# Experts of a mixture-of-experts layer taken in pairs: inner rows as 128 and 48, the two rests side by side in TensorE's columns and rows

### Which function is being tuned?

```python
x = _layernorm(x + _L0_attn_ref(x, w_in, w_out))
# experts
router_logits = x @ gate_w.T
probs = jax.nn.softmax(router_logits, axis=-1)
topk_w, topk_idx = jax.lax.top_k(probs, K)
topk_w = topk_w / jnp.sum(topk_w, axis=-1, keepdims=True)
combine = jnp.sum(jax.nn.one_hot(topk_idx, E, dtype=x.dtype) * topk_w[..., None], axis=1)
h = jax.nn.silu(jnp.einsum('th,eih->tei', x, experts_w1))
y = jnp.einsum('tei,ehi->teh', h, experts_w2)
routed_out = jnp.einsum('teh,te->th', y, combine)
g, u = jnp.split(x @ shared_gate_up.T, 2, axis=-1)
shared_out = jax.nn.silu(g) * u @ shared_down.T
x = _layernorm(x + routed_out + shared_out)
```

### What was edited?

Two experts make one step. An expert's 176 inner rows are split as IA = 128 and IB = 48 in place of 88 and 88. The full parts of the two experts are separate matmuls over the whole array. The two rests of 48 lie in one tile: in `up` the first expert's rest goes to output partitions 0 to 47, the second's to 64 to 111 (ODD = 64), in the same 128 columns of the bank; in `down_` they are input rows 0 to 47 and 64 to 111, into two banks. `hT` becomes 384 columns for each pair. w1 is laid out on the host with both experts side by side (704 values a partition); w2 with the two full parts and a third block for the rests, 768 values on 128 partitions, zeros where neither rest lies. SP loads weights and rows by pair, the rings hold 8 pairs of weights and 4 pairs of rows, and `keep_x` and `silu` work by pair. `weigh_y`, `put_rows` and `look` remain by expert and by four. PE's order is `turn_x(s)`, `up(s-1)`, `down_(s-2)` over pairs. The `over` branch is changed in the same way.

```diff
-            for e in range(U, E):
-                sp.wait_ge(xt_ready, e - U + 1)
-                sp.wait_ge(found_ready, (e - U) // G + 1)
-                load_rows(e)
-                if e + U < E:
-                    sp.wait_ge(ymm_ready, e - U + 1)
-                    load_weights(e + U)
+            def load_weights(j):
+                sp.dma_start(w1r[:, j % WP, :], w1[j * P:(j + 1) * P, :]).then_inc(w_ready[j % WP], 16)
+                sp.dma_start(w2r[:, j % WP, :], w2[j * P:(j + 1) * P, :]).then_inc(w_ready[j % WP], 16)
+            def load_rows(j):
+                u = 2 * j % U
+                sp.dma_start(xg[:, u:u + 2, :], rows_dram[2 * j * P:2 * (j + 1) * P, :].rearrange("(n p) w -> p n w", p=P)
+                             ).then_inc(xg_ready[j % UP], 16)
+            for j in range(UP, E // 2):
+                sp.wait_ge(xt_ready, j - UP + 1)
+                sp.wait_ge(found_ready, (2 * (j - UP) + 1) // G + 1)
+                load_rows(j)
+                if j + WP - UP < E // 2:
+                    sp.wait_ge(ymm_ready, j - UP + 1)
+                    load_weights(j + WP - UP)
...
+            def silu(j):
+                act.wait_ge(h_ready, j + 1)
+                if j >= UP:
+                    act.wait_ge(ymm_ready, j - UP + 1)
+                nc.scalar.activation(hT[:, j % UP, 0:HP], bank[2 + j % 2][:, 0:HP], ACT.Silu).then_inc(silu_ready, 1)
...
+            for s in range(1, E // 2 + 2):
+                if s <= E // 2:
+                    silu(s - 1)
+                if s >= 2:
+                    weigh_y(2 * (s - 2))
+                    weigh_y(2 * (s - 2) + 1)
...
+            def up(j):
+                pe.wait_ge(w_ready[j % WP], 32 * (j // WP + 1))
+                if j >= 2:
+                    pe.wait_ge(silu_ready, j - 1)
...
+                pe.wait_ge(xt_copied, j + 1)
+                h = bank[2 + j % 2]
+                for i in range(2):
+                    for c in range(DC):
+                        w = (i * DC + c) * I
+                        mm(h[:, i * P:(i + 1) * P], w1r[:, j % WP, w:w + IA],
+                           xgT[:, j % UP, i * D + c * P:i * D + (c + 1) * P], start=(c == 0), stop=(c == DC - 1))
                 for c in range(DC):
+                    for i in range(2):
+                        w = (i * DC + c) * I
+                        last = mm(h[i * ODD:i * ODD + IB, 2 * P:3 * P], w1r[:, j % WP, w + IA:w + I],
+                                  xgT[:, j % UP, i * D + c * P:i * D + (c + 1) * P], start=(c == 0), stop=(c == DC - 1))
                 last.then_inc(h_ready, 1)
+            def down_(j):
+                if j >= 2:
+                    pe.wait_ge(y_copied, 2 * (j - 1))
+                pe.wait_ge(silu_ready, j + 1)
+                y = [bank[4 + 2 * (j % 2) + i][:, 0:D] for i in range(2)]
+                for i in range(2):
+                    mm(y[i], hT[:, j % UP, i * P:(i + 1) * P], w2r[:, j % WP, i * D:(i + 1) * D], start=True, stop=False)
+                for i in range(2):
+                    r = slice(i * ODD, i * ODD + IB)
+                    last = mm(y[i], hT[r, j % UP, 2 * P:3 * P], w2r[r, j % WP, 2 * D:3 * D], start=False, stop=True)
                 last.then_inc(ymm_ready, 1)
...
+            def keep_x(j):
+                if j >= UP:
+                    dve.wait_ge(h_ready, j - UP + 1)
+                dve.wait_ge(xt_ready, j + 1)
+                v.tensor_copy(xgT[:, j % UP, :], bank[j % 2][:, 0:2 * D]).then_inc(xt_copied, 1)
```

More of the change, by code:

```diff
@@ L35 @@
 U = 8
-WU = 16
+UP = U // 2
+WP = 8
+IA, IB = P, I - P
+ODD = 64
+HP = 2 * P + P
 G = 4
@@ L170, in build @@
         meta_ready = sem("meta_ready")
-        w_ready = [sem(f"w_ready{u}") for u in range(WU)]
-        xg_ready = [sem(f"xg_ready{u}") for u in range(U)]
+        w_ready = [sem(f"w_ready{u}") for u in range(WP)]
+        xg_ready = [sem(f"xg_ready{u}") for u in range(UP)]
         put = [sem(f"put{u}") for u in range(U)]
@@ L403, in weigh_y @@
                     act.wait_ge(put[e % U], 16 * (e // U))
[L404 to L405 removed]
+                act.wait_ge(ymm_ready, e // 2 + 1)
+                nc.scalar.activation(ysb[:, e % U, :], bank[4 + e % 4][:, 0:D], ACT.Copy,
                                      scale=wts[:, e:e + 1]).then_inc(y_copied, 1)
[L408 to L409 removed]
+            for s in range(1, E // 2 + 2):
+                if s <= E // 2:
                     silu(s - 1)
[L411 to L412 removed]
+                if s >= 2:
+                    weigh_y(2 * (s - 2))
+                    weigh_y(2 * (s - 2) + 1)
             act.wait_ge(meta_ready, 1)
@@ L416, in _ @@
             with act.If(over > 0):
[L417 to L420, removed]
+                with act.Fori(0, E // 2) as n:
+                    for i in range(2):
+                        for t in range(TT):
+                            act.wait_ge(over_h, 2 * TT * n + i * TT + t + 1)
+                            nc.scalar.activation(hT[:, 0, 0:HP], bank[2][:, 0:HP], ACT.Silu).then_inc(over_silu, 1)
             for t in range(TT):
@@ L617, in down_, with turn_x @@
[L617 to L623, removed]
+            def turn_x(j):
+                pe.wait_ge(xg_ready[j % UP], 16 * (j // UP + 1))
+                if j >= 2:
+                    pe.wait_ge(xt_copied, j - 1)
+                for i in range(2):
+                    for c in range(DC):
+                        last = tp(bank[j % 2][:, i * D + c * P:i * D + (c + 1) * P],
+                                  xg[:, (2 * j + i) % U, c * P:(c + 1) * P], ident)
+                last.then_inc(xt_ready, 1)
@@ L624, in down_ @@
                 last.then_inc(ymm_ready, 1)
-            for s in range(E + 3):
-                if s < E:
+            for s in range(E // 2 + 2):
+                if s < E // 2:
                     turn_x(s)
-                if 1 <= s <= E:
+                if 1 <= s <= E // 2:
                     up(s - 1)
-                if s >= 3:
-                    down_(s - 3)
+                if s >= 2:
+                    down_(s - 2)
             over = pe.value_load(meta[0:1, 0:1], min_val=0, max_val=1)
@@ L636, in _ @@
                 pe.wait_ge(y_copied, E)
-                with pe.Fori(0, E) as n:
+                with pe.Fori(0, E // 2) as n:
                     pe.wait_ge(over_loaded, 32 * n + 32)
-                    for t in range(TT):
-                        for half in range(2):
+                    for i in range(2):
+                        r = slice(i * ODD, i * ODD + IB)
+                        for t in range(TT):
                             for c in range(DC):
-                                last = mm(bank[2][0:IH, half * P:(half + 1) * P],
-                                          w1r[:, 0, c * I + half * IH:c * I + (half + 1) * IH],
+                                mm(bank[2][:, i * P:(i + 1) * P], w1r[:, 0, (i * DC + c) * I:(i * DC + c) * I + IA],
+                                   x1T[:, c, t * P:(t + 1) * P], start=(c == 0), stop=(c == DC - 1))
+                            for c in range(DC):
+                                last = mm(bank[2][r, 2 * P:3 * P], w1r[:, 0, (i * DC + c) * I + IA:(i * DC + c + 1) * I],
                                           x1T[:, c, t * P:(t + 1) * P], start=(c == 0), stop=(c == DC - 1))
[L645 to L651, removed]
+                            last.then_inc(over_h, 1)
+                            pe.wait_ge(over_silu, 2 * TT * n + i * TT + t + 1)
+                            pe.wait_ge(over_added, 2 * (TT + 1) * n + i * (TT + 1) + t + 1)
+                            mm(bank[6][:, 0:D], hT[:, 0, i * P:(i + 1) * P], w2r[:, 0, i * D:(i + 1) * D],
+                               start=True, stop=False)
+                            last = mm(bank[6][:, 0:D], hT[r, 0, 2 * P:3 * P], w2r[r, 0, 2 * D:3 * D],
+                                      start=False, stop=True)
+                            last.then_inc(over_ymm, 1)
         @block.vector
@@ L815, in look @@
                 u = g * G % U
-                for j in range(G):
-                    dve.wait_ge(xg_ready[u + j], 16 * (g * G // U + 1))
+                for j in range(G // 2):
+                    dve.wait_ge(xg_ready[u // 2 + j], 16 * (g * G // U + 1))
                 own = cst[:, C_OWN + g * G:C_OWN + (g + 1) * G]
@@ L826, in look @@
                 v.tensor_scalar(rid[:, g * G:(g + 1) * G], found[:], MISS, None, ALU.add).then_inc(found_ready, 1)
[L828 to L837, removed]
+            def keep_x(j):
[3 more added lines that the diff above has]
+                v.tensor_copy(xgT[:, j % UP, :], bank[j % 2][:, 0:2 * D]).then_inc(xt_copied, 1)
+            for j in range(E // 2):
+                keep_x(j)
+                if 2 * j % G == 0:
+                    look(2 * j // G)
             over_n = dve.value_load(meta[0:1, 0:1], min_val=0, max_val=1)
@@ L849, in _ @@
                 dve.wait_ge(over_zidx, 5)
[L850 to L855, removed]
```

(18 more changed lines are left out.)

56 lines of the change are left out of this document (17 added, 39 removed).

### What did one profiled run look like?

The page is one execution under the profiler, slowest core; times in us unless marked ns, Lnnn a source line. Parts: engine busy times, 40 slices in busy tenths (PEclk is TensorE's granted clock), DMA queues, the critical chain, the costliest instruction groups (busy, mean ns, idle before and its releaser), DMA issues.

```text
span 325.8 us, 4368 instructions
## 1 busy us (share of the span) xinstructions
PE 230.6 (71%) x1308; PEld 186.7 (57%) x1308; DVE 138.3 (42%) x441; ACT 99.1 (30%) x198; POOL 129.9 (40%) x129
## 2 busy tenths in 40 slices
PE   4999967373661736999999999798999899910000
PEld 3768856233231224457988899587888789900000
DVE  0349989791526101125232333232222343105996
ACT  1352755402223000101444444234333334420100
POOL 3013554877637771000444444334444445430000
PEclk9999999879575795999999999899999999965555
DMA  7999998853413335100999999989999961119851
GB/s 289 346 424 429 421 293 240 297 208 138 138 42 149 127 137 175 49 0 22 275 298 296 313 308 297 264 254 288 280 292 283 295 191 47 53 55 391 286 174 48
DMA packets 37193, 72.59 MB, mean 223 GB/s; under 512 B 5816, under 2 KB 24874, under 8 KB 36144
## 3 DMA queue, kind: packets, MB, share of 16 engines
q1 hardware_dynamic: 31216, 56.67, 53.2%
q0 software_dynamic: 5376, 14.56, 12.6%
q10 hardware_dynamic: 576, 1.05, 0.9%
HBM read 45.65 MB, written 28.70 MB: 228 GB/s over the span
## 4 chain that ended last, share of the span: by engine, by line
PE 50%; DVE 22%; issue 13%; DMA 10%; ACT 2%; another core or an unknown queue 1%; SPq 1%; POOL 0%; POOLq 0%; DVEq 0%; ACTq 0%
PE bank L612 15%; PE bank L622 14%; PE bank L434 7%; DMA xg<-slot_rows 6%; PE bank L540 4%; PE bank L600 3%; PE bank L525 3%; DVE w2r L867 2%; DVE mask L737 1%; DMA w2r<-part_rows 1%; DVE bst L872 1%; DVE base L870 1%; DVE base L869 1%; DVE w2r L868 1%
## 5 line engine op out<-in xcount | busy, mean ns | idle before, releaser
L299 POOL DMA_INDIRECT part_rows<-shared_mem,rid x64 | 62.3, 974 | 102.8 <-ACT shared_mem L405 61.8
L612 PE MATMUL bank<-shared_mem,w1r 128*88 128x128 f32 x512 | 67.5, 275 | 7.9 <-DVE shared_mem L832 4.0
L622 PE MATMUL bank<-w2r,shared_mem 88*128 88x256 f32 x256 | 66.5, 383 | 0.0
L612 PEld LDWEIGHTS bank<-shared_mem,w1r 128*88 128x88 f32 x512 | 59.2, 158 | 10.5 <-issue 10.5
L282 POOL DMA_INDIRECT slot_rows<-x,slot x48 | 48.1, 1003 | 26.6 <-issue 13.9
L832 DVE COPY shared_mem<-bank 128x256 f32<-128x256 f32 x64 | 26.4, 422 | 62.3 <-PE bank L600 51.6
L622 PEld LDWEIGHTS bank<-w2r,shared_mem 88*128 88x128 f32 x256 | 44.0, 192 | 3.8 <-ACT shared_mem L405 0.2
L405 ACT ACTIVATE shared_mem<-bank,wts 128x256 f32<-128x256 f32 x64 | 30.4, 474 | 37.3 <-PE bank L622 36.7
L434 PE MATMUL bank<-xT,win 128*128 128x256 f32 x160 | 37.9, 396 | 4.3 <-DMA xT<-x_t 4.3
L398 ACT ACTIVATE shared_mem<-bank 88x256 f32<-88x256 f32 x64 | 24.3, 380 | 54.2 <-PE bank L612 49.5
L434 PEld LDWEIGHTS bank<-xT,win 128*128 128x128 f32 x160 | 31.4, 199 | 9.9 <-DMA win<-w_in 4.3
(11 more groups left out here) (94 smaller groups left out, 205.8 us busy)
## 6 DMA issues: line engine op xcount, KB each, us to landing
w1r<-w SPq DMA_DIRECT2D x64, 176.0 KB
w2r<-w SPq DMA_DIRECT2D x64, 176.0 KB
slot_rows<-xg SPq DMA_DIRECT2D x1, 10752.0 KB, 36.0
xg<-slot_rows SPq DMA_DIRECT2D x64, 168.0 KB
w2r<-part_rows SPq DMA_DIRECT2D x8, 768.0 KB, 6.0
win<-w_in SPq DMA_DIRECT2D x5, 256.0 KB, 6.7
xT<-x_t ACTq DMA_DIRECT2D x4, 256.0 KB, 5.6
xtok<-x_tok SPq DMA_DIRECT2D x1, 1024.0 KB, 10.7
```

Source lines behind the costliest of these rows:

```text
L299: nc.gpsimd.indirect_dma_start(part_dram, bass.IndirectOffsetOnAxis(ap=rid[:, e:e + 1], axis=0), ysb[:, e % U, :], None, bounds_check=T * ...
L612: last = mm(bank[2 + e % 4][0:IH, half * P:(half + 1) * P], w1r[:, e % WU, c * I + half * IH:c * I + (half + 1) * IH], xgT[:, e % U, c * P ...
L622: last = mm(bank[6 + e % 2][:, 0:D], hT[0:IH, e % U, c * P:(c + 1) * P], w2r[0:IH, e % WU, c * D:(c + 1) * D], start=(c == 0), stop=(c == 1))
```

### What were the times without the change?

| what | value |
|---|---|
| median of three runs | 333.19 us (328.73 to 333.88) |
| the profiled execution | 327.67 us, its span 325.8 us |
| mean granted TensorE clock | 0.869 of full speed |
| PE busy | 230.6 us, 71% of the span, 1,308 matmul instructions |
| weight loads busy | 186.7 us, 57% |
| DVE, ACT, POOL busy | 138.3, 99.1 and 129.9 us |
| bytes moved | 72.59 MB, a mean of 223 GB/s |

### Faster or slower?

Run time went down by 5.4%.

The changed kernel takes 315.94 us (median of 313.14 to 318.33), the kernel before 332.69: a ratio of 0.946, with a 95% interval of 0.930 to 0.962. (Times in this document are medians of all runs, while ratios and intervals compare only the runs of the faster of two states, so the quotient of two medians, here 0.950, is a little off.) Forecast were 323 us and faster; the gain is 16.8 us where 10 were summed up. Run again later, with both kernels on one chip, it was 315.51 against 332.04, 0.955 (0.944 to 0.967).

The account below looks back on a forecast made before the run. PE at 1.96 and DMA at 2.18 us an expert were taken to share the bound. The loop falls from 136.7 to 126.2 us, -10.0 with the tail, so 323 us from the 333.19 median; range 312 to 337.

Parts of the forecast that it names:

- the forecast itself: Whole kernel: rests overlap fully, PE step 3.78 us, DMA step 3.85 us a pair; 323 us, 317 to 328, chance 0.62.
- rival E: PE's loop step: changes of strips are free, step 3.06 us, DMA bounds at 3.85; 318 or 315 us, chance 0.08.
- The signs named for the forecast: Loop: rests in about 0.45 us, gaps near 0.1 us, steps of 3.8 us, over 310 GB/s, `look` hardly waiting for `xg`.
- The four changes: PE's step: going full, columns, full, rows, full drains PE, costing 0.72 us per pair, bounds 0 and 0.72.
- Rival C: PE's step: 64 wide rests don't overlap, or changing strips costs that much more; step 4.65 us, 347 us, chance 0.11.
- the 1.4 us carried over from before: Expert loop: time lost beyond PE's need outside the stretch where loads run, kept in the new loop's sum.
- The lower end, 3.73: DMA step per pair with 20 ns fixed cost per packet: 3.73 us; by bytes alone 3.96, 3.85 taken.
- Rival B: Loop's loads: the sum of all engines limits at 289 GB/s, a pair takes 4.48 us; 337 us, chance 0.19.
- the eleven engines: w2's 88-partition transfers ran on 11 of 16 DMA engines, each carrying 43.5 KB per expert, the others 27.5 KB.
- The packet count: Queue q1: 31,216 packets less 28,000 rows leave 3,216 closing packets, 320 short of 221 x 16, or 64 x 5.
- The tail: After the last `down_`: two evictions and two puts follow rather than one put; +0.5 us.
- Theory 4: Formed in the experiments: w2 transfers not on all 128 partitions send engines where others write in SBUF, slowing both.

### Why was the prediction right or wrong?

**Where the number fell.** 315.94 us lies in the stated range of 312 to 337, but below the 317 to 328 of the forecast itself, among rival E's 315 to 318, and E isn't what happened: its step of 3.06 didn't come. The signs named for the forecast came in the main, except one: `look` still waited 18.4 us for `xg` (21.0 before).

**Right in direction and price: PE.** Strips 64 wide overlap like those of 32 in the earlier trace rows. The four changes cost 3.75 - 3.06 = 0.69 us a pair, with 0.72 forecast from strips of another width and another matmul length. The step is 3.75 with 3.78 forecast. The rule of the Trainium skill's page "TensorEngine Tiling (Array Packing)", Key Properties, that a change of mode drains TensorE, agrees with all of this, and the run with three changes in place of four moved the step by 0.20. Rival C had no part.

**Mis-sized: the DMA step.** The sum had 25 steps at 3.85 us set by the loads, and 2 us for two bounds so close together. The loads' own step is 3.48, below the 3.73 to 3.96 of the prediction, so PE's 3.75 set all 32. That is 25 x 0.10 = 2.5 us, 7 x 0.03 = 0.2, the 2 us and the 1.4 us carried over from before: 6.1 of the 6.7 us between 126.2 and the 119.5 measured. The other 0.6 is no error of the loads: the transposes of the first two pairs, 0.49 us each, stand ahead of the loop's first `up`, and 0.4 us were lost elsewhere. The lower end, 3.73, took its 26.7 GB/s an engine from the zeroing of `slot_rows`, which stores from SBUF to DRAM, while the loads of the loop go the other way. Rival B fails as well: 289 GB/s was no limit of all bytes.

**Wrong in its reason: the eleven engines.** The packet count was read rightly; the changed kernel's q1 row agrees: 22,368 rows of memory and 125 x 16 closing packets make 24,368. But the step from there to "the busiest engine sets the pace" failed. With w2 spread evenly over 96 partitions the time fell by 1%; with 128 partitions, and the busiest engine's load on every engine, it fell by 3.5%. That the forecast had the loads faster at all is luck: its fall of 9% in the busiest engine's bytes points the right way for a reason that isn't the cause. What the change gained on this side came from w2 lying on all 128 partitions in one transfer, and it was more, from 2 x 2.18 = 4.36 us a pair to 3.48. The DMA share, which the prediction read under rival B, was the warning: at 0.92 to 1.04 the engines were near full in every kernel with the low rate, and what differs is how much they moved meanwhile, 273 to 307 GB/s against 344 in the changed kernel at 0.99.

**Which part gave what.** On one chip: 332.0 before, 320.0 with w2 on 128 partitions alone, 315.5 for the whole change. So 12.0 us come from where w2 lies, a side effect of the layout by pairs, and 4.5 from all the rest. The largest part of the rest is the overlap in PE: by the steps 32 x (3.93 - 3.75) = 5.8 us, with 4.8 forecast, less what the longer tail takes back. The split holds in this order only: with the loads at 4.36 us a pair a step of 3.75 on PE would have been hidden, which no run tried.

**Smaller terms.** The tail grew by 1.4 us, not 0.5: four puts stand in line at 1.28 us each. The start came 1.3 us later; some 0.8 of it is there before the loop, and the rest fits the longer first transposes and copy. A second profile of the changed kernel starts its loop at 149.85, so most of that 0.8 is scatter. The costs set at nothing (silu, copies, `weigh_y`) stayed hidden: silu of 384 columns takes 492 ns, with 0.49 forecast.

**What stays open.** Theory 4 names the set of partitions as the cause, and five layouts bear it out; that two engines meet in one part of SBUF was only argued, as no view shows which engine writes where. The Trainium skill has the matching picture: its page "SBUF — State Buffer", section "Door 1: The DMA port swizzle (why `[64,N]` ≈ `[32,N]`)", maps partitions to 16 ports, and "DMA: Bandwidth & Descriptors", section The descriptor swizzle, says that each engine of a 128-partition transfer writes one port of its own. Port load by that map can't be all of it: padded to 128 partitions, w2 puts 8 rows on each of the ports that 88 and 96 partitions load with 8, and it was faster. A pairing of engine and port could fit these layouts, but no run here shows it directly.

### What carries over to other kernels?

When several streams load at once, try each of them on all 128 partitions in one transfer, with zeros where need be: 15% more bytes in the loop's loads took 3.5% off the time here, and cutting a 128-partition load in two added 8%. Before an imbalance is blamed, take PE's work away and see what the loads need alone: two single runs put both bounds in their order. Side by side, rests of 48 saved half of their time here (0.87 us a pair), but each change of strips took about 0.17 us back, so the changes are to be counted, and work of one kind put together.

### What did the runs show of the hardware?

- The 16 DMA engines moved 273 to 307 GB/s at a share of 0.92 to 1.04 with w2 on 88, 96, 88 + 40 or 64 + 64 partitions, and 333 to 372 at 0.95 to 1.02 with 128.
- Two column strips of 64 (8 instructions in 0.57 us where 8 in a row take 0.87) and two row strips of 64 (4 in 0.64 where 4 take 0.87) run side by side like three of 32; the four changes of a step cost 0.69 us together, 0.17 each on average.
- PE's clock stayed at 1.00 of full speed from 160 to 240 us in the changed kernel, where it was 0.98 from 160 to 260 us before. With half of PE's work left out it was 0.81 in the kernel before and 1.00 in the changed one, at 52 and 53 busy us of 80.
